# Strided tokens, a reordered first attention with Wv2's remainder in halves, and transposes that wait bank by bank

### Which function is being tuned?

```python
x = _attn(_ln(x, g1, b1), _ln(x, g1, b1), Wq1, Wk1, Wv1, Wo1, bo1) + x   # 16 heads of 64, over the tokens
x = _attn(_ln(x, g2, b2), context, Wq2, Wk2, Wv2, Wo2, bo2) + x          # 16 heads of 64, over the context
x = _geglu_ff(_ln(x, g3, b3), Wp, bp, Wf, bf) + x
# second module: 16 heads of 16 over the context (no norm ahead of it), then a feed-forward block
out = softmax((x @ Wq + bq) * SCALE @ (xf @ Wk + bk).T) @ (xf @ Wv + bv) @ Wo + bo
return x + out + gelu(layernorm(out) @ W1 + b1) @ W2 + b2
```

### What was edited?

The tokens come from the host with the partition ahead of the batch, so that a load takes rows of 1 KB with a stride of 2 KB; the vector columns are loaded ahead of the weights. The first norm turns both batches, then treats them as one. Wk2's high part moves from ScalarE to GpSimd. Wv2's remainder is subtracted by halves of its columns, each with its own count, the second after the first attention's last normalization. The order of the steps around the first attention changes on TensorE, ScalarE and VectorE, and fillers are left out. In the third attention each transpose bank waits for its own reader alone.

```diff
-HI_ORDER = ["wq1a", ..., "ctx0", "wk2", "wv2", "wq2",
+HI_ORDER = ["wq1a", ..., "ctx0", "wv2", "wq2",
-POOL_HI = ["wq3", "w2a", "w2b"]
+POOL_HI = ["wk2", "wq3", "w2a", "w2b"]
...
# weight_lo
-        for t in range(KT):
-            for c in (slice(0, 512), slice(512, INNER)):
+        for c in (slice(0, 512), slice(512, INNER)):
+            for t in range(KT):
                 ins = eng.tensor_tensor(lo[:, t, c], raw[:, t, c], f32(hi[:, t, c]), ALU.subtract)
+            if w == "wv2" and c.start == 0:
+                ins.then_inc(done, 1)
+                eng.wait_ge(k.a_norm, 2 * A_STEPS)
...
# sync_program
-        load(f"x{b}", k.x[:, b, :], a["x"][b])
+        load(f"x{b}", k.x[:, b, :], a["x"][:, b, :])
+    load("consts", k.consts[:, :], a["vectors"])
...
# pool_program: wk2's high part in four copies of 128x512
-    lo("wq1a", "wv1a", "wv1b", "ctx0", "wk2")
+    lo("wq1a", "wv1a", "wv1b", "ctx0")
+    hi_lo("wk2")
...
# a_tensor_projections
         pe.wait_ge(k.ln_hi, KT * B)
-        pe.wait_ge(k.ln_full, KT * B)
...
# a_tensor_turn
+    if i == 2:
+        pe.wait_ge(k.b_kl_done, 1)
...
# a_tensor_heads (a_tensor_project(0) now waits for all B)
-    pe.wait_ge(k.a_v_dve, B)
+    pe.wait_ge(k.a_v_dve, b + 1)
...
-K_BANK = [0, 2, 0, 4, 5] + ...
+K_BANK = [4, 2, 0, 4, 5] + ...
...
# b_tensor_values
     if n == 0:
-        pe.wait_ge(k.lo_pool, LO["wv2"])
+        pe.wait_ge(k.lo_pool, LO["wv2a"])
     if n == 3:
+        pe.wait_ge(k.lo_pool, LO["wv2"])
...
# d_tensor_turn
-    pe.wait_ge(k.d_pt_act, w)
-    pe.wait_ge(k.d_pt_dve, w)
     for j in range(2):
+        pe.wait_ge((k.d_pt_act, k.d_pt_dve)[j], w)
...
# tensor_program
-    keep_clock(nc, k, 7, 7)
-    norm_turn(nc, pe, k, 0, 0)
-    keep_clock(nc, k, 7, 2)
-    norm_turn(nc, pe, k, 0, 1)
-    keep_clock(nc, k, 7, 8)
+    keep_clock(nc, k, 7, 9)
+    for b in range(B):
+        norm_turn(nc, pe, k, 0, b)
+    keep_clock(nc, k, 7, 6)
...
     a_tensor_scores(nc, pe, k, 3)
-    keep_clock(nc, k, 7, 3)
     a_tensor_heads(nc, pe, k, 1)
-    keep_clock(nc, k, 7, 2)
     b_tensor_keys(nc, pe, k, 0)
+    a_tensor_project(nc, pe, k, 0)
     a_tensor_turn(nc, pe, k, 2)
-    a_tensor_project(nc, pe, k, 0)
+    b_tensor_keys(nc, pe, k, 1)
     a_tensor_heads(nc, pe, k, 2)
-    b_tensor_keys(nc, pe, k, 1)
     a_tensor_turn(nc, pe, k, 3)
...
# scalar_program
-    norm_scalar(nc, act, k, 0, 0)
     weight_hi(nc, act, k, "wq1a")
-    norm_scalar(nc, act, k, 0, 1)
+    norm_scalar(nc, act, k, 0, 0, B)
...
     a_scalar_exps(nc, act, k, 1, 0)
-    weight_hi(nc, act, k, "wk2")
     a_scalar_turned(nc, act, k, 0)
...
     a_scalar_heads(nc, act, k, 0)
+    a_scalar_turned(nc, act, k, 1)
     a_scalar_exps(nc, act, k, 2, 0)
-    a_scalar_turned(nc, act, k, 1)
+    a_scalar_heads(nc, act, k, 1)
     a_scalar_exps(nc, act, k, 2, 1)
+    b_scalar_keys(nc, act, k, 0)
     a_scalar_exps(nc, act, k, 3, 0)
-    a_scalar_heads(nc, act, k, 1)
-    b_scalar_keys(nc, act, k, 0)
+    a_scalar_exps(nc, act, k, 3, 1)
     a_scalar_turned(nc, act, k, 2)
-    a_scalar_exps(nc, act, k, 3, 1)
+    b_scalar_keys(nc, act, k, 1)
     a_scalar_heads(nc, act, k, 2)
-    b_scalar_keys(nc, act, k, 1)
     a_scalar_turned(nc, act, k, 3)
-    b_scalar_values(nc, act, k, 0)
     weight_hi(nc, act, k, "wq2")
     a_scalar_heads(nc, act, k, 3)
+    b_scalar_values(nc, act, k, 0)
...
# vector_program
-    for b in range(B):
-        norm_rest(nc, dve, k, 0, b)
+    norm_rest(nc, dve, k, 0, 0, B)
...
     a_vector_norm(nc, dve, k, 1, 0)
+    a_vector_norm(nc, dve, k, 1, 1)
     a_vector_values(nc, dve, k, 1)
-    a_vector_norm(nc, dve, k, 1, 1)
...
     a_vector_norm(nc, dve, k, 2, 1)
-    a_vector_turned(nc, dve, k, 2)
     b_vector_keys(nc, dve, k, 0)
     a_vector_norm(nc, dve, k, 3, 0)
+    a_vector_turned(nc, dve, k, 2)
     a_vector_norm(nc, dve, k, 3, 1)
```

More of the change, by code:

```diff
@@ L51 @@
 ROWS = ["L0_xattn_bo1", "L0_xattn_bo2", "L0_xattn_bf", "L1_xattn_bo", "L1_xattn_b2"]
-HI_ORDER = ["wq1a", "wk1a", "wq1b", "wk1b", "wq1c", "wk1c", "wq1d", "wk1d", "wv1a", "wv1b", "ctx0", "wk2", "wv2", "wq2",
+HI_ORDER = ["wq1a", "wk1a", "wq1b", "wk1b", "wq1c", "wk1c", "wq1d", "wk1d", "wv1a", "wv1b", "ctx0", "wv2", "wq2",
             "ctx1", "wo2a", "wo2b", "wk3", "wv3", "wp0", "wp1", "wp2", "wp3", "wfa", "wfb", "w1a", "w1b"]
 DVE_LO = HI_ORDER[1:8]
-POOL_HI = ["wq3", "w2a", "w2b"]
-POOL_LO = HI_ORDER[:1] + HI_ORDER[8:-2] + POOL_HI[:1] + HI_ORDER[-2:] + POOL_HI[1:]
+POOL_HI = ["wk2", "wq3", "w2a", "w2b"]
+POOL_LO = [*HI_ORDER[:1], *HI_ORDER[8:11], *POOL_HI[:1], *HI_ORDER[11:-2], *POOL_HI[1:2], *HI_ORDER[-2:], *POOL_HI[2:]]
 HI = {w: i + 1 for order in (HI_ORDER, POOL_HI) for i, w in enumerate(order)}
+POOL_LO.insert(POOL_LO.index("wv2"), "wv2a")
 LO = {w: i + 1 for order in (DVE_LO, POOL_LO) for i, w in enumerate(order)}
@@ L289, in norm_turn @@
     for t in range(KT):
-        ins = nc.tensor.transpose(norm_bank(k, r, b, t)[:, b * N:(b + 1) * N], src[:, b, t * 128:(t + 1) * 128], k.ident[0:N, 0:N])
+        ins = nc.tensor.transpose(k.bank[4 + t][:, b * N:(b + 1) * N], src[:, b, t * 128:(t + 1) * 128], k.ident[0:N, 0:N])
     ins.then_inc(k.ln_turned, 1)
-def norm_bank(k, r, b, t):
-    return k.bank[t if r == 0 and b else 4 + t]
 def norm_affine(k, r):
@@ L320, in norm_scalar @@
             act.wait_ge(k.ln_full, KT * at + n)
-        src = norm_bank(k, r, b, t)[:, tok]
+        src = k.bank[4 + t][:, tok]
         if r == 3:
@@ L425, in sync_program @@
     for b in range(B):
-        load(f"x{b}", k.x[:, b, :], a["x"][b])
+        load(f"x{b}", k.x[:, b, :], a["x"][:, b, :])
+    load("consts", k.consts[:, :], a["vectors"])
     for i in range(4):
         load(f"wq1{'abcd'[i]}", k.raw1[0][:, i, :, :], a["wq1"][i])
-        if i == 0:
-            load("consts", k.consts[:, :], a["vectors"])
         load(f"wk1{'abcd'[i]}", k.raw1[1][:, i, :, :], a["wk1"][i])
@@ L483, in hi_lo @@
         pool.wait_ge(k.loaded[load], 16)
-        nc.gpsimd.tensor_copy(hi, raw).then_inc(k.hi_pool, 1)
+        if w == "wk2":
+            for t in range(KT):
+                for c in (slice(0, 512), slice(512, INNER)):
+                    ins = nc.gpsimd.tensor_copy(hi[:, t, c], raw[:, t, c])
+            ins.then_inc(k.hi_pool, 1)
+        else:
+            nc.gpsimd.tensor_copy(hi, raw).then_inc(k.hi_pool, 1)
         lo(w)
@@ L621, in a_tensor_project @@
         pe.wait_ge(k.x_done, b)
+    else:
+        pe.wait_ge(k.a_v_dve, B)
     for u in range(U):
@@ L703 @@
 AHEAD = 3
-K_BANK = [0, 2, 0, 4, 5] + [2 * ((n - AHEAD + 1) % 2) for n in range(5, B_STEPS)]
+K_BANK = [4, 2, 0, 4, 5] + [2 * ((n - AHEAD + 1) % 2) for n in range(5, B_STEPS)]
 V_STEP = {7: 6, 8: 7, 9: 8, 11: 9, 12: 10, 13: 11}
@@ L717, in b_tensor_keys @@
         pe.wait_ge(k.lo_pool, LO["ctx1"])
-    if n < AHEAD:
+    if 0 < n < AHEAD:
         pe.wait_ge(k.a_exp, 2 * (A_STEPS - 1 + n % 2))
-    if n == 2:
-        pe.wait_ge(k.b_kl_done, 1)
     if n in (3, 4):
@@ L1789, in core_layout @@
         turned[:, b, :, 0:S] = context_rows(context[b].T)
-    return {"x": x, "ctx": turned}
+    return {"x": x.transpose(1, 0, 2), "ctx": turned}
 def kernel(**inputs):
```

### What does the profiler show before the change?

How to read it: one execution, slowest core, us unless ns; L and a number is a source line. 1 busy time by engine, 2 the same in 40 slices (tenths; PEclk the granted TensorE clock), 3 DMA queues, 4 the chain that set the end, 5 groups by cost and what they waited for, 6 DMA issues and landing times.

```text
span 213.8 us, 4700 instructions; the slowest of 8 cores (211.4 to 213.8 us)
## 1 busy us (share of the span) xinstructions
PE 201.4 (94%) x1746; PEld 168.2 (79%) x1746; DVE 139.3 (65%) x302; ACT 144.6 (68%) x403; POOL 76.6 (36%) x65
## 2 busy tenths in 40 slices
PE   6899998998999999999999999799999999989994
PEld 5899876876887878778787789699978666668993
DVE  1866568650558998975886776743358888596532
ACT  2646989927366988986885577444638989577661
POOL 2302649645740456644620152500049900011300
PEclk9999999999999999999999999999999999999998
DMA  4999999960300004000000730330122000000001
GB/s 76 301 313 324 289 345 325 300 221 0 98 3 0 0 0 167 34 3 0 0 3 2 273 124 5 80 65 0 35 62 51 3 0 3 2 5 0 3 0 43
DMA packets 5426, 19.01 MB, mean 89 GB/s; under 512 B 1134, under 2 KB 1708, under 8 KB 4252
## 3 DMA queue, kind: packets, MB, share of 16 engines
q1 hardware_dynamic: 5404, 18.72, 28.8%
HBM read 16.93 MB, written 0.23 MB: 80 GB/s over the span
## 4 chain that ended last, share of the span: by engine, by line
PE 75%; DVE 8%; ACT 7%; issue 6%; DMA 2%; POOL 1%; SPq 0%; DVEq 0%; POOLq 0%; ACTq 0%
PE banks L236 15%; PE banks L222 9%; PE banks L227 8%; PE banks L223 8%; PE banks L802 5%; PE banks L788 5%; PE banks L1139 4%; PE banks L774 4%; PE banks L1298 3%; PE banks L623 3%; PE banks L1124 2%; ACT a_probs L660 2%; DMA x_tokens<-in_x 2%; PE banks L1157 2%; DVE d_probsT L1261 2%
## 5 line engine op out<-in xcount | busy, mean ns | idle before, releaser
L866 ACT ACTIVATE b_probs<-banks,b_neg_max 112x375 f32<-112x375 f32 x32 | 18.1, 572 | 2.8 <-DVE b_neg_max L854 2.6
L276 POOL TENSOR_TENSOR ln_rstd<-ln_var_eps,minus_half 112x1 f32<-112x1 f32 (+1 forms) x7 | 4.3, 613 | 42.8 <-DVE ln_var_eps L262 42.8
L236 PE MATMUL banks<-ctxT,wk_hi 128*128 128x378 f32 x60 | 18.7, 366 | 0.3 <-ACT b_probs L866 0.3
L1242 ACT ACTIVATE d_probs<-banks,d_neg_max 112x375 f32<-112x375 f32 x32 | 18.1, 576 | 1.1 <-DVE d_neg_max L1230 1.1
L877 DVE TENSOR_SCALAR b_probs<-b_probs,b_rsums 112x375 f32<-112x375 f32 x32 | 17.2, 578 | 0.6
L236 PE MATMUL banks<-wv_hi,ctxT 128*126 128x512 f32 (+1 forms) x54 | 16.4, 364 | 0.0
L1298 PE MATMUL banks<-ident 128*128 128x128 f32 x80 | 14.5, 341 | 1.6 <-POOL ident L470 1.6
L1230 DVE TENSOR_REDUCE d_neg_max<-banks 112x2 f32<-112x750 f32 x16 | 14.9, 937 | 0.5 <-PE banks L1124 0.2
L854 DVE TENSOR_REDUCE b_neg_max<-banks 112x2 f32<-112x750 f32 x16 | 14.9, 932 | 0.3 <-PE banks L774 0.3
L1298 PEld LDWEIGHTS banks<-ident 128*128 128x128 f32 x80 | 13.2, 250 | 2.1 <-POOL ident L470 1.6
L826 ACT ACTIVATE b_k_hi<-banks 128x378 fp32r<-128x378 f32 x16 | 8.0, 500 | 9.9 <-PE banks L236 9.7
(11 more groups left out here) (174 smaller groups left out, 632.1 us busy)
## 6 DMA issues: line engine op xcount, KB each, us to landing
wp_raw<-in_wp SPq DMA_DIRECT2D x1, 2048.0 KB, 20.9
w_raw<-in_w SPq DMA_DIRECT2D x2, 1024.0 KB, 7.5
wk_raw<-in_wk SPq DMA_DIRECT2D x5, 256.0 KB, 6.7
wq_raw<-in_wq SPq DMA_DIRECT2D x4, 256.0 KB, 6.3
wv_raw<-in_wv SPq DMA_DIRECT2D x2, 512.0 KB, 9.2
wk_raw<-in_wk SPq DMA_DIRECT2D x1, 1024.0 KB, 14.9
wv_raw<-in_wv SPq DMA_DIRECT2D x1, 1024.0 KB, 18.2
wo<-in_wo SPq DMA_DIRECT2D x1, 1024.0 KB, 21.8
```

Of the source, the lines that this page charges most:

```text
L236: ins = nc.tensor.matmul(out, c if turned else w, w if turned else c, start=(i == 0), stop=(i == len(passes) - 1))
L866: nc.scalar.activation(k.b_P[:, 2 * (w % B_BUFS) + j, 0:S], k.bank[2 * p + j][0:N, 0:S], ACT.Exp, bias=k.b_nm[:, p, j:j + 1], accum_out=k. ...
L1242: nc.scalar.activation(k.d_P[:, i % 2, 2 * half + j, 0:S], k.bank[2 * half + j][0:N, 0:S], ACT.Exp, bias=k.d_nm[:, half, j:j + 1], accum_o ...
```

### How long did it take before?

| what | value |
|---|---|
| time, median of 3 runs | 215.06 us (214.68 to 215.26) |
| time of the profiled execution | 215.86 us |
| its span on the slowest core | 213.8 us |
| TensorE busy (products) | 201.4 us, 94% |
| VectorE busy | 139.3 us, 65% |
| ScalarE busy | 144.6 us, 68% |
| GpSimd busy | 76.6 us, 36% |
| chain of work that ended last | TensorE 75%, VectorE 8%, ScalarE 7%, issue 6% |

### What did the forecast say?

TensorE, nearly full from 38 us on, and before that ScalarE were taken to pace the reordered stretch. First attention 2.0, start 0.6 and third attention 0.4 us made 3.0 us, 215.06 to 212.0 us, range 210.3 to 214.3.

### Faster or slower?

The kernel now needs 2.4% less time.

The kernel takes 210.11 us (median of 5 runs, 209.52 to 210.29) against 215.06 us, a ratio of 0.976 with a 95% interval of 0.974 to 0.978: faster by 4.95 us, below the forecast range.

A forecast was written before the change was run, and what follows sets the result against it.

The forecast's parts named there:

- The first attention: TensorE's first attention: Wk2's conversion off ScalarE, one wait and fillers gone; at most 2.45 us, of which 2.0 taken.
- a ceiling of 2.45 us: First attention on TensorE: wait of 0.80 us and fillers of 0.94 and 0.71 us go, at most 2.45 us.
- The wait of 0.80 us for the second batch's values: First attention: heads product 0 on TensorE no longer waits 0.80 us for the second batch's values.
- Wk2's move to GpSimd, put first: First attention: Wk2's conversion, 1.93 us inside ScalarE's full stretch, goes to GpSimd at some 2.1 us.
- GpSimd in time for the key product: GpSimd, free at 28.1 us, ends conversion and remainders near 35.6 us; second attention's first key product need not wait.
- The start: Ahead of the first projection: fillers fall by 0.86 us, weight's remainder earlier, later joint token pass takes some back: 0.6 us.
- my deduction for it: At the start, the later finish of the joint token pass takes back some of the 0.86 us, leaving 0.6 us.
- The strided tokens: Start: the two strided token loads were put at nothing.
- The third attention: Transposes' 1.3 us of waits for VectorE's copies shrink; scores stay paced by maxima and exponentials: 0.4 us.
- What follows shifts as a whole: The work that follows on TensorE is as full as before and shifts as a whole.
- The strongest way the other way: TensorE without fillers at half clock near 35 us or at the start: 4.4 us lost, 216.5 us; slower: 0.09.

### Why was the prediction wrong in size?

**The main cause.** The change is worth 4.95 us (215.06 to 210.11 us). The larger part, 3.44 us a core, came off between the first projection and the second attention's first query product (49.45 to 46.01 us): four obstacles ahead of TensorE went together, namely Wk2's conversion in ScalarE's queue, the late place of one copy in ScalarE's order, fillers on a full TensorE, and the conversion of Wq2 ahead of ScalarE's last copy. Put back one at a time into the changed kernel the first three cost 0.93, 0.87 and 1.28 us; the fourth, 0.86 us, is read from the traces alone. Another 1.71 us came off ahead of the first projection in the profiled executions (some 1.3 us by all executions), 0.34 us off the third attention.

**The first attention, forecast at 2.0 us: right mechanism, mis-sized term; it measured 3.44 us.** I took a ceiling of 2.45 us, one wait of 0.80 us and fillers of 0.94 and 0.71 us, and deducted for a wait that the new order would open. None opened: TensorE was busy 10.00 of 10.00 us from 28 to 38 us and 12.00 of 12.00 from 38 to 50 us, on the slowest core. The ceiling itself was too low, because it left out a wait of 0.66 us ahead of the second output projection, which the trace of before had (ScalarE's conversion of Wq2, its copy of the last heads, the projection on TensorE):

```profile
48.71 1.91 ACT L395 ACTIVATE wq_hi<-wq_raw 128x2048 fp32r<-128x2048 f32 x1
50.51 0.54 ACT L690 ACTIVATE a_oT<-banks 128x448 f32<-128x448 f32 x1
...
51.14 3.68 PE L623 MATMUL banks<-wo,a_oT 128*112 128x256 f32 x16 [0.66 <-issue]
```

The projection began just behind that copy, which stood behind the conversion. The new order of ScalarE no longer puts a copy of the second attention's values ahead of the conversion. The conversion ran from 42.62 to 44.53 us, the copy of the last heads followed at 44.66, and the projection began at 45.81 us without a wait:

```profile
42.62 1.91 ACT L391 ACTIVATE wq_hi<-wq_raw 128x2048 fp32r<-128x2048 f32 x1
44.66 0.55 ACT L698 ACTIVATE a_oT<-banks 128x448 f32<-128x448 f32 x1
...
45.81 3.62 PE L631 MATMUL banks<-wo,a_oT 128*112 128x256 f32 x16
```

From the last heads product to this projection took 3.04 us before and 2.18 after; the kernel before with only Wk2 moved kept the 3.03. No run undid this step by itself. Going by steps, 0.86 us came off ahead of the first heads product, 1.05 us between the first two, 0.63 between the second and the last, 0.86 from there to the second output projection, and 0.06 behind it. Of the 0.63 us, 0.43 is the second pair of fillers by the run with the fillers put back; what the other 0.2 us are no run took apart.

**The wait of 0.80 us for the second batch's values: gone, but by ScalarE's queue and not by the count that the change relaxes.** That count is of VectorE's copy of these values, which in the kernel before had ended at 32.45 us. ScalarE's copy of them ended at 33.28 us, the heads product began at 33.49, and the changed kernel still requires ScalarE's copy. With Wk2 put back on ScalarE and the count relaxed the wait was 0.80 us again; with only Wk2 moved and the old count there was none. The relaxed count has another use: in the new order VectorE's copy ends at 31.41 us, after the heads product began at 30.74.

**Wk2's move to GpSimd, put first: true, but weak alone.** On the kernel before it saved 0.39 us of the stretch (214.95 against 215.32 us in the same comparison, an interval that includes no change). The first heads product moved up by 0.77 us, but 0.37 us was given back ahead of the second, which waited for a copy behind four exponentials. In the new order the same move is worth 0.93 us.

**GpSimd in time for the key product: held, with a wrong margin.** I forecast 2.1 us for the conversion and the remainder's end at 35.6 us; the conversion took 2.68 us in four pieces. The remainder still ended at 34.41 us, 0.04 us ahead of the key product, since GpSimd began on the conversion at 26.28 us, 1.8 us earlier than I had reckoned, with the earlier start.

The Trainium skill, in "GPSIMD Engine Reference", section "Engine selection", puts an operation with two inputs on GpSimd at about twice VectorE's time, and one with a single input at roughly line rate. The traces agree on two inputs: a 128x512 remainder took GpSimd 1.27 us and VectorE 0.68 us. With a single input, the conversion of Wk2 took GpSimd 2.68 us against ScalarE's 1.93; no run here has VectorE do it.

**Wv2's remainder in halves: no term in the sum.** In the changed kernel the first half ended at 40.29 us and the first product with it began at 42.29. Both halves in one go, 2.89 and 2.53 us from 37.40 us on, would have ended near 42.8 us, so the halves keep off a wait of some 0.5 us, an estimate from these rows; no run undid them.

**The start, forecast at 0.6 us and priced by fewer fillers: the wrong wait; 1.71 us in the profiled executions, some 1.3 us by all.** That ScalarE converts the first weight ahead of the tokens I had named, but given no price. I read the slowest core alone, where the fillers did end last. On five of the eight cores of before TensorE had finished them and waited 0.4 to 2.2 us for GpSimd's first weight remainder. Another of those cores, in the timeline of TensorE before:

```profile
7.88 1.96 PE L1298 MATMUL banks<-ident 128*128 128x128 f32 x16
10.44 0.34 PE L222 MATMUL banks<-xT_hi,wq_hi 128*128 128x224 f32 x1 [0.59 <-POOL wq_lo L416]
```

After, seven of eight wait for it, 0.34 to 1.44 us. The four records left out are worth 0.49 us there (sixteen took 1.96), so with them the projection would come at most 0.15 us later on those seven: fewer fillers brought little. What did is ScalarE's order: with the norm's high parts for both batches put ahead of the first weight, the projection started at 9.90 instead of 8.57 us, 1.33 us later. The kernel before had only the first batch's parts there, so its own order is not priced exactly. The medians of kernels with the same start also differ by some 0.4 us between executions: 8.49 to 8.94 us in the changed kernel and the runs that left the start alone, 9.85 and 10.28 us in the two kernels with the start of before.

The earlier load of the vector columns is an untested rival for a part of it. In the trace of before ScalarE's first norm step, which stood ahead of the first weight, waited for these columns on seven of eight cores, to between 6.00 and 7.34 us. On the core where TensorE then waited 2.19 us:

```profile
7.19 0.89 ACT L326 ACTIVATE xT_hi<-banks,vector_columns 128x112 fp32r<-128x112 f32 x2 [4.96 <-DMA vector_columns<-in_vectors]
7.98 0.62 ACT L395 ACTIVATE wq_hi<-wq_raw 128x512 fp32r<-128x512 f32 x1
```

After, ScalarE began on that weight as its load landed, at 6.07 to 7.13 us. No run put the column load back, nor the norm by batches. On the seven cores that wait for the remainder the joint pass held nothing up, so my deduction for it was for nothing.

**The strided tokens, forecast at nothing: held.** With contiguous tokens the first projection started at a median of 8.75 us, among the 8.26 to 9.31 us of the changed kernel. On four cores of before the second batch's statistics had started only at 5.02 to 5.56 us, against 3.59 to 3.87 after; as contiguous tokens in the changed kernel gave 3.60 to 3.95 us, and strided ones with the norm first gave 4.94 and 5.10 us on two cores, the layout is not the reason. What is stays open.

**The third attention, 0.4 us: held, by the traces alone.** Its last stretch fell from 45.95 to 45.61 us, and the transposes' idle time from 1.4 to 0.0 us. The stretch took 45.60 to 45.63 us, by medians of the cores, in all six kernels with the changed transposes, and 45.95 in both without. The waits were 1.4 us, the gain 0.34: in the trace of after the scores wait 0.4 us for ScalarE's exponentials instead, as the forecast had it that these pace them, and where the rest went no row shows. No run undid this part by itself.

**What follows shifts as a whole: held.** The 107 us between took 107.07 us and then 107.12.

**The strongest way the other way, a clock fallen without fillers: it did not come, but it is no fancy.** Granted clock was 1.00 on the cores of the changed kernel but for two at 0.999, and no wait of TensorE's was seen from 24 to 56 us. The run that put the norm's high parts ahead of the first weight shows what it would have cost: 1.61 us more, on two cores that came out of some 1.9 us of idling at the half clock. "TensorE: Matmul & The Clock Gate" in the Trainium skill, in "The HAM clock gate", says that the clock is set by how busy the engine has lately been; those two cores agree, though four others of the same run kept 1.00 after waits of 1.96 and 1.97 us.

The sum is therefore 1.71 + 3.44 + 0.34 - 0.05 = 5.44 us by medians of stretches in the profiled executions, or some 5.0 us with 1.3 us for the start, against 3.0 us forecast, and the time of 210.11 us lies 0.2 us under the range's lower end. The steps that failed are the first attention's term, 2.0 us under a ceiling of 2.45 where 3.44 were measured, and the start's price, taken from fillers where GpSimd's first remainder was the wait.

### What carries over to other kernels?

Where one engine is the pace, list every wait and every filler of it in the stretch, on all cores and not only the slowest, and take the sum as the ceiling; deduct only for a new wait that a row names. Two obstacles ahead of the same instruction cover one another: here either cost 0.86 or 0.87 us alone, both together 1.05, so to take away only one looks nearly worthless. Taking load off an engine pays only as far as the order of its queue lets the work that others wait for move up.

### What did the runs show of the hardware beyond that?

Swapping two of ScalarE's first steps, the norm's high parts and the first weight's, cost 2.3 us where its delay was 1.33 us: in the profiled execution the longer wait left two of eight cores at the granted clock of 0.50, which is 1.2 GHz, for some 3 us of the products behind it (on one of them 15 records from 10 to 13 us instead of 29 on the same core of the changed kernel). Six cores waited 1.89 to 1.97 us, and two of them fell.
